# Third attention of a four-layer network on one core: steps of eight heads instead of four, score products of 32 rows side by side in four banks

### What is the reference?

```python
q = q * cos + _rotate_half(q) * sin
k = k * cos + _rotate_half(k) * sin
scores = jnp.einsum('bhqd,bhkd->bhqk', q, k) * inv_sqrt_d
scores = jnp.maximum(scores + attention_mask, jnp.finfo(scores.dtype).min)
w = jax.nn.softmax(scores.astype(jnp.float32), axis=-1)
attn_output = jnp.einsum('bhqk,bhkd->bhqd', w, v)
a_scores = jnp.einsum('bhqd,bhkd->bhqk', q, a_k) * inv_sqrt_d      # a_k, a_v: of the context rows
a_scores = jnp.tanh(gate) * jax.nn.softmax(a_scores, axis=-1)
attn_output = attn_output + jnp.einsum('bhqk,bhkd->bhqd', a_scores, a_v)
return attn_output.transpose(0, 2, 1, 3).reshape(bsz, q_len, hid) @ Wo
```

### What was edited?

A step has eight heads for the batch's own keys and all 32 heads for the context, so a tile is five steps and a batch ten. Its scores are four products of 32 rows each, one for each quarter of the rows, into four banks (for the context eight products of 256 columns); the four banks are the one set of scores, and the next step's products wait until VectorE has read both halves of it. Masking, exponentials and copies are done in halves of a step or groups of two heads, and probabilities have two buffers instead of four. Queries, values and mask have a second buffer, the loop over batches is written out, and the last tile's output of a batch is done in the next batch's first steps. The four projections of the next batch are done two to a step. The seven steps of weight rounding are spread over the batches. The zero-padded key matrices are half and a quarter as large.

```diff
-        QC = P // (HQ * HD2)
-        NQ = H2 // HQ
+        NQ = P // (HQ * HD2)
         W = HQ * HD2
-        SELF = C * HQ
-        CROSS = C
-        TU = SELF + CROSS
+        SELF, TU = C * 2, C * 2 + 1
         BU = TB * TU
...
-        l2_kdiag = attn_region.take([P, C, HQ, 2, S])
-        l2_akdiag = attn_region.take([P, C, H2 // C, SK])
-
-
-
-        l2_vwide = attn_region.take([P, W + TB * H2 * W])
-        l2_avwide = attn_region.take([P, W + H2 // 2 * W])
-        l2_v_at = l2_vwide[:, W:].rearrange("p (n w) -> p n w", w=W)
-        l2_av_at = l2_avwide[:, W:].rearrange("p (n w) -> p n w", w=W)
-        l2_mask = attn_region.take([P, TB, S])
-        l2_qT = attn_region.take([P, C, S])
+        l2_kdiag = attn_region.take([P, C, HQ, S])
+        l2_akdiag = attn_region.take([P, C, HQ, SK])
+
+
+
+        VW, AVW = W + TB * H2 * W, W + H2 // 2 * W
+        l2_vwide = attn_region.take([P, 2, VW])
+        l2_avwide = attn_region.take([P, 2, AVW])
+        l2_mask = attn_region.take([P, 2, TB, S])
+        l2_qT = attn_region.take([P, 2, C, S])
...
-        l2_prob = attn_region.take([P, LAG, 1024])
-        l2_probT = scratch.take([P, 2, 8, P])
+        l2_prob = attn_region.take([P, 2, NQ, BANK])
+        l2_probT = scratch.take([P, NQ, BANK // P, P])
...
-        l2_sc = [bank(1, 2), bank(3, 2)]
+        s_act_own = sem("l2_gate_set")
+
+        l2_sc = [bank(1 + g) for g in range(NQ)]
...
+            def prepare(b):
+
+                rotated(b, 0, l2_qT[:, b % 2, :, :])
                 rotated(b, 1, l2_kT)
+                pool.wait_ge(s_l2_rot, 2 * b + 3)
                 for c in range(C):
+                    for half in range(2):
+                        if b:
+                            pool.wait_ge(s_score, SCORE0 + BU * (b - 1) + TU + 2 * c + half + 1)
+                        pool.tensor_tensor(l2_kdiag[:, c, 2 * half:2 * half + 2, :], l2_kT[:, c:c + 1, :].to_broadcast([P, 2, S]),
+                                           four_of[:, 2 * half:2 * half + 2].unsqueeze(2).to_broadcast([P, 2, S]),
+                                           ALU.mult).then_inc(s_l2_diag, 1)
+                if b:
+                    pool.wait_ge(s_score, SCORE0 + BU * b)
                 for c in range(C):
                     pool.tensor_tensor(l2_akdiag[:, c, :, :],
+                                       l2_akT[:, c:c + 1, b * SK:(b + 1) * SK].to_broadcast([P, HQ, SK]),
+                                       four_of.unsqueeze(2).to_broadcast([P, HQ, SK]), ALU.mult).then_inc(s_l2_diag, 1)
...
+            prepare(0)
+            for b in range(B):
+                if b + 1 < B:
+                    ln_gpsimd(pool, b + 1 + 4 * B)
+                    clamp_mask(b + 1)
+                context_sums(b, 0)
+                if b + 1 < B:
+                    prepare(b + 1)
+                context_sums(b, 1)
...
+            def scores(u):
+                b, j, k = u // BU, u % BU // TU, u % TU
+                if u:
+                    pe.wait_ge(s_shift, SHIFT0 + 2 * u)
+                if u % BU == 0:
+                    pe.wait_ge(s_l2_rot, 2 * b + 3)
+                if j == 0:
+                    pe.wait_ge(s_l2_diag, 6 * b + (k + 1 if k < SELF else 6))
+                for g in range(NQ):
+                    rows = slice(W * g, W * g + W)
+                    if k < SELF:
+                        c, half = k // 2, k % 2
+                        ins = pe.matmul(l2_sc[g], l2_qT[rows, b % 2, c, j * P:(j + 1) * P],
+                                        l2_kdiag[rows, c, 2 * half:2 * half + 2, :].rearrange("p a k -> p (a k)"), start=True, stop=True)
+                    else:
+                        for c in range(C):
+                            ins = pe.matmul(l2_sc[g][:, c * HQ * SK:(c + 1) * HQ * SK], l2_qT[rows, b % 2, c, j * P:(j + 1) * P],
+                                            l2_akdiag[rows, c, :, :].rearrange("p h k -> p (h k)"), start=True, stop=True)
+                ins.then_inc(s_score, 1)
...
+            def turn_probs(u, g):
+                n = NQ * u + g
+                pe.wait_ge(s_exp, EXP0 + 2 * u + g // 2 + 1)
+                if n >= 2:
+                    if n % 2 == 0:
+                        pe.wait_ge(s_pt, TURN0 + n // 2)
+                    else:
+                        pe.wait_ge(s_pt_b, n // 2)
+                for t in range(BANK // P):
+                    ins = pe.transpose(l2_pt_ps[n % 2][:, t * P:(t + 1) * P], l2_prob[:, u % 2, g, t * P:(t + 1) * P], ident[:, :])
+                ins.then_inc((s_ptT, s_ptT_b)[n % 2], 1)
...
+            scores(0)
+            for u in range(B * BU):
+                b, v = u // BU, u % BU
+                if u + 1 < B * BU:
+                    scores(u + 1)
+                for g in range(NQ):
+                    turn_probs(u, g)
+                    weigh(NQ * u + g - 2)
+                if b and v == 0:
+                    turn_sums(b - 1, 1)
+                if b and v == 1:
+                    result(b - 1, 1)
+                if b + 1 < B:
+                    if v == 2:
+                        turn(b + 1)
+                    if v in (3, 4):
+                        project(b + 1, 2 * (v - 3))
+                        project(b + 1, 2 * (v - 3) + 1)
+                    if v == 5:
+                        project_values(b + 1)
+                if v == 6:
+                    turn_sums(b, 0)
+                if v == 7:
+                    result(b, 0)
+                if b == 0 and v == 8:
+                    pe.wait_ge(s_res, 4 * NT + 2)
+                    f2_weights_tensor(pe, bank(0)[:, 0:2])
+            for n in (NQ * B * BU - 2, NQ * B * BU - 1):
+                weigh(n)
+            turn_sums(B - 1, 1)
+            result(B - 1, 1)
...
+            def exps(u, r):
+                j, k = u % BU // TU, u % TU
+                act.wait_ge(s_shift, SHIFT0 + 2 * u + r + 1)
+                if k < SELF:
+                    for n in range(4 * r, 4 * r + 4):
+                        g, a = n // 2, n % 2
+                        h = 16 * (k // 2) + HQ * g + 2 * (k % 2) + a
+                        ps = l2_prob[:, u % 2, g, a * S:(a + 1) * S]
+                        ins = act.activation(ps, ps, ACT.Exp, bias=l2_neg[:, u % 2, n:n + 1], accum_out=l2_sum[:, j, h:h + 1])
+                else:
+                    ps = l2_prob[:, u % 2, 2 * r:2 * r + 2, :]
+                    ins = act.activation(ps, ps, ACT.Exp)
+                ins.then_inc(s_exp, 1)
+
+            def evac(n):
+                act.wait_ge(s_ptT, TURN0 + n // 2 + 1)
+                if n >= NQ:
+                    act.wait_ge(s_pv, PV0 + n - NQ + 1)
+                act.activation(flat(l2_probT[:, n % NQ, :, :]), l2_pt_ps[0], ACT.Copy).then_inc(s_pt, 1)
...
-        s_act_own = sem("l2_gate_set")
+            for r in range(2):
+                exps(0, r)
+            for u in range(B * BU):
+                b, v = u // BU, u % BU
+                evac(NQ * u)
+                if b and v == 0:
+                    products_out(b - 1, 1)
+                if v == TU:
+                    products_out(b, 0)
+                if u + 1 < B * BU:
+                    exps(u + 1, 0)
+                evac(NQ * u + 2)
+                if u + 1 < B * BU:
+                    exps(u + 1, 1)
+                if b + 1 < B:
+                    if v == 2:
+                        turn_evac(act, turns, xT)
+                    if v == 5:
+                        values_out(b + 1)
+            products_out(B - 1, 1)
...
+            def shift(u, r):
+                b, j, k = u // BU, u % BU // TU, u % TU
+                if u % BU == 0 and r == 0:
+                    dve.wait_ge(s_mask_ok, b + 1)
+                if r == 0:
+                    dve.wait_ge(s_score, SCORE0 + u + 1)
+                    if u >= 2:
+                        dve.wait_ge(s_ptT, TURN0 + 2 * u - 2)
+                        dve.wait_ge(s_ptT_b, 2 * u - 2)
+                    if u >= 2 and (u - 2) % TU == SELF:
+                        dve.wait_ge(s_csum, 2 * ((u - 2) // TU + 1))
+                if k < SELF:
+                    settle(dve)
+                    for n in range(4 * r, 4 * r + 4):
+                        g, a = n // 2, n % 2
+                        st.mark(dve.tensor_tensor_reduce(out=l2_prob[:, u % 2, g, a * S:(a + 1) * S],
+                                                         in0=l2_sc[g][:, a * S:(a + 1) * S], in1=l2_mask[:, b % 2, j, :],
+                                                         scale=1.0, scalar=float(np.finfo(np.float32).min),
+                                                         op0=ALU.add, op1=ALU.max, accum_out=l2_max[:, u % 2, n:n + 1]))
+                    st.wait()
+                    dve.tensor_scalar(l2_neg[:, u % 2, 4 * r:4 * r + 4], l2_max[:, u % 2, 4 * r:4 * r + 4], -1.0, None,
+                                      ALU.mult).then_inc(s_shift, 1)
+                else:
```

(168 more changed lines are left out.)

259 lines of the change are left out of this document (57 added, 202 removed).

### What did one profiled run look like?

How to read it: one execution, slowest core, us unless ns; L and a number is a source line. 1 busy time by engine, 2 the same in 40 slices (tenths; PEclk the granted TensorE clock), 3 DMA queues, 4 the chain that set the end, 5 groups by cost and what they waited for, 6 DMA issues and landing times.

```text
span 1251.5 us, 16413 instructions
## 1 busy us (share of the span) xinstructions
PE 899.1 (72%) x5314; PEld 615.3 (49%) x5314; DVE 679.1 (54%) x1762; ACT 382.3 (31%) x931; POOL 322.8 (26%) x375
## 2 busy tenths in 40 slices
PE   5888788869688865877269979799888644236661
PEld 3455454546576654775246546455445322125551
DVE  1454188732366654534346857668696787662222
ACT  1222122213011111221046766657566333111110
POOL 2100000000121110540542424405422122126773
PEclk8887699969788895898599989989899556557886
DMA  5000500000000004596400000000000910113446
GB/s 204 1 0 0 149 11 0 0 10 1 1 1 0 0 10 150 185 297 196 158 1 2 10 0 0 8 0 2 7 1 2 389 61 1 68 37 67 77 76 134
DMA packets 30562, 72.48 MB, mean 58 GB/s; under 512 B 6792, under 2 KB 17737, under 8 KB 28878
## 3 DMA queue, kind: packets, MB, share of 16 engines
q1 hardware_dynamic: 22062, 56.61, 12.9%
q0 software_dynamic: 8448, 15.21, 6.3%
HBM read 57.63 MB, written 14.17 MB: 57 GB/s over the span
## 4 chain that ended last, share of the span: by engine, by line
issue 34%; PE 26%; DVE 17%; POOL 13%; DMA 5%; ACT 3%; SPq 1%; POOLq 0%; DVEq 0%; ACTq 0%
PE psum L1245 3%; PE psum L1742 3%; POOL scratch L1667 3%; POOL attn_region L1646 2%; PE psum L1716 2%; DMA ffn_region<-in_f_experts_dram 2%; PE psum L880 1%; DVE attn_region L1941 1%; POOL scratch L2628 1%; POOL l_sums L2636 1%; POOL scratch L822 1%; POOL scratch L1354 1%; PE psum L1770 1%; POOL attn_region L1653 1%; PE psum L1254 1%
## 5 line engine op out<-in xcount | busy, mean ns | idle before, releaser
L1861 ACT ACTIVATE attn_region<-attn_region 128x256 f32<-128x256 f32 x256 | 126.8, 497 | 39.7 <-DVE attn_region L1946 38.7
L1941 DVE CUSTOM_DVE_ANT_0 attn_region<-psum,attn_region 128x256 f32<-128x256 f32 x256 | 93.2, 420 | 32.7 <-PE psum L1742 31.0
L1742 PE MATMUL psum<-attn_region 64*128 64x512 f32 (+1 forms) x320 | 106.9, 659 | 2.6 <-POOL attn_region L1646 1.6
L199 POOL TENSOR_TENSOR ln_rstd<-ln_mv,minus_half 128x2 f32<-128x2 f32 x20 | 13.9, 697 | 344.3 <-DVE ln_mv L183 334.2
L1295 DVE SCALAR_TENSOR_TENSOR scratch<-scratch,psum 128x256 f32<-128x256 f32 x36 | 15.2, 421 | 131.9 <-ACT scratch L1282 131.9
L1750 PEld LDWEIGHTS psum<-ident,attn_region 128*128 128x128 f32 x320 | 35.1, 142 | 61.5 <-issue 44.6
L1871 ACT ACTIVATE scratch<-psum 128x512 f32<-128x512 f32 x80 | 46.6, 583 | 47.7 <-PE psum L1750 47.7
L574 PE MATMUL psum<-ffn_region,xT 128*128 128x512 f32 x128 | 60.5, 620 | 0.7 <-ACT xT L214 0.7
L1754 PE MATMUL psum<-ident,attn_region 128*128 128x128 f32 x320 | 49.2, 277 | 13.2 <-DVE scratch L1957 13.0
L2636 POOL DMA_INDIRECT l_sums<-ffn_region,scratch x32 | 50.6, 1582 | 28.0 <-DVE ffn_region L2761 21.1
L1667 POOL TENSOR_TENSOR scratch<-attn_region 128x512 f32<-128x512 f32 x16 | 20.4, 1277 | 131.5 <-ACT attn_region L1865 131.0
(11 more groups left out here) (386 smaller groups left out, 2077.5 us busy)
## 6 DMA issues: line engine op xcount, KB each, us to landing
ffn_region<-in_f_experts_dram SPq DMA_DIRECT2D x33, 384.0 KB, 5.1
attn_region<-in_f_experts_dram SPq DMA_DIRECT2D x4, 3072.0 KB, 20.1
l_expert_rows<-prob SPq DMA_DIRECT2D x16, 256.0 KB, 4.6
ffn_region<-in_f_w_dram SPq DMA_DIRECT2D x1, 2048.0 KB, 11.9
attn_region<-in_l_wo_dram SPq DMA_DIRECT2D x1, 2048.0 KB, 15.1
l_rows<-scratch SPq DMA_DIRECT2D x2, 1024.0 KB, 5.0
attn_region<-in_l_w_dram SPq DMA_DIRECT2D x1, 1536.0 KB, 6.9
ffn_region<-in_f_gate_dram SPq DMA_DIRECT2D x1, 1408.0 KB, 5.8
```

The source lines that it names most:

```text
L1742: ins = pe.matmul(l2_sc[u % 2][:, n * BANK:(n + 1) * BANK], l2_qT[rows, c, j * P:(j + 1) * P], keys, start=True, stop=True)
L1861: ins = act.activation(l2_prob[:, u % LAG, g * S:(g + 1) * S], l2_prob[:, u % LAG, g * S:(g + 1) * S], ACT.Exp, bias=l2_neg[:, u % LAG, g: ...
L1941: st.mark(dve.tensor_tensor_reduce(out=l2_prob[:, u % LAG, g * S:(g + 1) * S], in0=l2_sc[u % 2][:, g * S:(g + 1) * S], in1=l2_mask[:, j, : ...
```

### How fast was the old version?

| | |
|---|---|
| measured, median of 3 | 1252.15 us (1246.05 to 1259.24) |
| the profiled execution | 1253.42 us, span 1251.5 us |
| TensorE (matmul) busy | 899.1 us, 72% of the span |
| VectorE busy | 679.1 us, 54% |
| ScalarE busy | 382.3 us, 31% |
| GpSimd busy | 322.8 us, 26% |
| score products of the third attention, first to last | 642.7 to 957.7 us |
| its last output product | ends at 971.0 us |

### Did it help?

New time over old: 1.0264, so slower.

The changed kernel took 1290.27 us (median of 4, 1280.01 to 1299.21), the kernel before 1254.74 us (median of 4, 1246.05 to 1259.24). The ratio is 1.0264, with a 95% interval of 1.0154 to 1.0375. It is slower, and the forecast was 1229 us. Ratios and intervals here are of the fast executions alone, without the changed kernel's at 1299.21 us for instance, so they differ a little from the quotients of the medians.

A forecast was written before the change was run, and what follows sets the result against it. The prediction took TensorE to bound the middle of a batch and waits to bound the joints between batches. Gains of 27 and 8 us less 12 gave 23 us less: 1229 us, between 1203 and 1254.

The forecast's parts named there:

- TensorE loses some 1.1 us of every 5.3 us for eight heads: Score products in mid-batch: four of 32 rows run side by side in about the time of two of 64, 1.13 us.
- the forecast 5.3: Time in us of a step of eight heads in mid-batch, expected to stay about the same, gaining nearly nothing.
- ScalarE and VectorE would bound a step at 5.3 us: Mid-batch step: ScalarE's 5.1 us, VectorE's 4.3 us and small work, plus VectorE's 0.5 us wait for scores, are uncovered.
- 27 us of gain at the joints: Three joints between batches: 8 to 10 us saved at each, as last tile's output and values lie inside running steps.
- 8 in the last batch: Last batch: 8 us saved, its weight rounding partly absorbed elsewhere.
- 12 us for paired projections: Projections two to a step, each 1.99 us: VectorE and the steps wait some 4 us more a batch.
- The strongest way to slower: Single score set and paired projections cost 1 us more on each of 40 steps, 40 us; slower had chance 0.12.

### Why was the prediction wrong?

**The main cause.** The forecast was 1229 us. The changed kernel took 1290.27 us against 1254.74 (ratio 1.0264), because its value products, the ones that multiply the turned probabilities by the values, lost their side-by-side work on TensorE. Each writes 32 of the 128 output rows, in two passes. Before, a step of four heads issued them over all four quarters of the rows, and sixteen passes took 0.58 us. In the change the eight passes of a group of two heads write one quarter, then four transposes come, then the next quarter's eight: 0.99 us for eight. With only the order altered, so that two quarters alternate, the changed kernel took 1240.28 us (0.9864 of the kernel before); with four quarters in turn and a second buffer, 1227.83 us (0.9808). The loss has two parts of about one size. Thirty-two passes took 4 x 0.99 = 3.96 us with transposes between the quarters, 2.46 us without them but still one quarter behind the other (1237.53 us, 0.9829), and 1.08 us with the quarters in turn.

**The step that failed: what the change adds to TensorE.** The prediction took "TensorE loses some 1.1 us of every 5.3 us for eight heads" as the whole effect on TensorE and had no term for the value products, whose number is unchanged. Per eight heads they went from 2 x 0.58 to 4 x 0.99 us, 2.8 us more against 1.1 us less. The transposes add 0.3 us, since four now take 0.59 us instead of 0.49 or 0.53. Over the stage: 160 groups at 0.99 us are 158 us, where 80 steps at 0.58 us were 46, so 112 more; scores went from 64 x 1.06 + 16 x 1.82 = 97 us to 32 x 1.07 + 8 x 1.10 = 43, so 54 less; the transposes went from 80 x 1.02 = 82 to 160 x 0.59 = 94, so 12 more. The sum is 70 us more, counted at full clock. The profile has 57: TensorE busy 341.61 us in the stage instead of 284.81. The kernel before spent part of its stage at the lower clock (granted 0.95 on average, against 1.00), which lengthens its busy time; that this is the missing 13 us is likely and not shown. The time that a step of eight heads needs became 7.38 us in place of the forecast 5.3.

**The price stood in the profile before.** Four transposes of 128 columns took 0.49 us, 0.12 us for each, whereas a pass of the value products, also of 128 columns, took 0.58/16 = 0.036 us. So more than three ran at a time, which the duration of a single one (283 ns before and 275 after, on the mean) hides. The diff puts the quarter outside of everything else, and eight passes at 0.12 us are 0.98 us; 0.99 was measured. The Trainium skill, in "TensorE: Matmul & The Clock Gate", Part 3 on packing small matmuls, says that a product of fewer than 128 rows or columns leaves most of the array idle. Its section "Why this matters for your kernels" says to put the outputs of such products at different groups of 32 partitions, so that each has a column group of the array to itself. The traces agree: eight passes in one quarter took 1.06 us, sixteen in two 1.07, thirty-two in four 1.08.

**What uncovers what.** The forecast said that ScalarE and VectorE would bound a step at 5.3 us once TensorE is relieved. That was right for a kernel in which TensorE is relieved: with the value products over four quarters a step without a projection is 5.30 us in the timeline, and ScalarE is busy 5.24 us of it (690.28 to 695.58). It is not the mean: the 40 steps, those with projections and at the lower clock among them, take 300.62/40 = 7.5 us each. The changed kernel never came there; TensorE was busy 95% of its stage, and ScalarE's copies waited 88 us for turned probabilities, where they had waited 48.

**The joints between batches.** The forecast had 27 us of gain at the joints and 8 in the last batch, against 12 us for paired projections, 23 less in sum. With the value products four quarters wide the ratio 0.9808 is 24 us less (15 to 33 by its interval). That this is close to the 23 may be luck: the kernel also has a second buffer, and the terms were not measured apart. Of the 12 us the traces show a part: VectorE waited 8.0 us for projections before, 25.7 in the changed kernel and 13.6 with the value products four wide. What the joints gave is seen better. Before, VectorE waited 21.3 us for GpSimd's sums, once at the end of each of the four batches, and no such wait is left in the changed kernel: in its stage TensorE idles 18 us (359.42 - 341.61) in place of 44 (328.32 - 284.81), and that 26 us is why 57 us more of busy time cost only 31.

**The other side.** The strongest way to slower was put down as the engines locked together by the one set of score banks, giving 1269 us. Slower was right, the way was not. Reordering the value products alone, with that set of banks and the paired projections in place, gives all the loss back and more, and VectorE's waits for scores were 43.0 us in the changed kernel against 42.4 before. The lock itself exists: in the kernel with the value products mended, computing each step's scores twice made the stage 26.7 us longer, with VectorE's waits for scores up from 36.8 to 69.2 us, though TensorE had been idle 64 us of the stage without the second computation (300.62 - 236.40).

**What stays open.** How far TensorE looks ahead wasn't found. Four passes in each quarter, one quarter after the other, overlapped as well as if interleaved (0.66 against 0.65 us for sixteen). Eight in each, one quarter after the other, overlapped in part (2.46 us for thirty-two, against 1.08 interleaved). Transposes between the groups cut it off: without them 32 passes took 1.5 us less, and the changed kernel's last three groups, with none between them, took 1.99 us instead of 3 x 0.99. Why they do, and whether fewer than four would, isn't shown.

### What carries over to other kernels?

When a diff regroups work, read for every matmul of fewer than 128 rows or columns which part of the array its neighbours in the stream use, and divide the block's time by its passes; a single one's duration shows nothing. Keep products of different quarters next to each other, taking turns; only then count a block's time as its passes in the fullest quarter. Don't put products of the whole array between them. Then ask where in the cycle an engine's work stands: 34 us added among the value products made the stage 7.5 us longer, 33 us between VectorE's last read of scores and its next made it 26.7 us longer.

### What did the runs show of the hardware?

- While the quarters take turns, the time of a block of 32-column products goes by the quarter that has most of them: 1.06, 1.07 and 1.08 us for 8, 16 and 32 passes with eight in each quarter. Four score products of 32 rows into four banks took as long as two of 64 rows into two, 1.07 and 1.06 us.
- The overlap outlasts four passes in a row in one quarter (0.66 us for sixteen against 0.65) but only in part eight: 2.46 us for thirty-two against 1.08. With four transposes between the quarters there is none: 4 x 0.99 us for the same thirty-two.
- TensorE's mean granted clock was 1.00 in the stage of the changed kernel, at 95% busy, 0.95 in the kernel before, at 87%, and 0.92 with the value products four quarters wide, at 79%; it doesn't follow the busy share strictly, with 0.98 at 85% for two quarters alternating. Full is 2.4 GHz and the lower level 1.2. In the kernel with four quarters in turn, TensorE worked 1.6 of the 4.3 us from 718.0 to 722.3 us and the clock fell to the lower level, 0.50 in the next 2.1 us, where eight passes of scores took 2.09 us instead of 1.14. The relief is thus worth less than its count at full clock.

```profile
722.30:724.40 2.10, 2.10 (x10) 0.59 (x10) 0.00 (x0) 0.00 (x0) 0.00 (x0) 0.50 0.00 0
```

```profile
722.31 2.09 PE L1731 MATMUL psum<-attn_region 32*128 32x512 f32 x8
```
